# An input front that loads x first and runs image by image, and a gated convolution without GpSimd

### Which function is being tuned?

```python
xn = _layernorm(x)
x = x + _L0_attn_ref(xn, ...) + _L0_ffn_ref(xn, ...)

def _L0_attn_ref(x, ...):
    h = jax.nn.silu(x @ down_w + down_b)
    h = _ttt_linear(h, wq, wk, wv, wo, ...)
    h = _ln(h, ln_w, ln_b)
    return h @ up_w + up_b

def _L0_ffn_ref(x, ...):
    def _twist(x):
        o_r, o_i, p_r, p_i = jnp.split(x, 4, axis=-1)
        return jnp.concatenate([p_r, -p_i, -o_r, o_i], axis=-1)
    gf = _global_net(x.mean(axis=1, keepdims=True), ...)
    out = x
    for _ in range(3):
        tf = _coupling_net(out, ...)
        coupling = 0.1 + adaptive_range * (0.7 * gf + 0.3 * tf - 0.5) * 2.0
        out = out + coupling * _twist(out)
    return out

xn = _layernorm(x)
x = x + _L1_attn_ref(xn, ...) + _L1_ffn_ref(xn, ...)

def _L1_attn_ref(x, ...):
    u = x @ W_x.T + b_x
    g = sigmoid(x @ W_g.T + b_g)
    h = conv(u, conv_w) + conv_b
    u = u * g + h * (1.0 - g)
    ...
```

### What was edited?

In the front, x is loaded before the constants; of these only the identity comes early, the rest with the late weights. ScalarE loads its table for the square root ahead of the data, takes over the normalization (scale and shift) from VectorE and issues five of the small loads. Statistics, scales, transposes and hidden products of different images are interleaved, and the hidden products have eight banks instead of four. The twist, a matrix product and a copy by ScalarE before, becomes two copies of 64 partitions for each image on GpSimd, with the sign folded into the coupling's coefficients. The coupling network's first layer no longer waits for the late weights, and part of the scan's constants is made after the coefficients. In the convolution ScalarE makes the first tap, and VectorE does the difference and the gate that GpSimd did.

```diff
-    tw = np.zeros((P, P))
-    for dst, src, sign in ((0, 2, 1), (1, 3, -1), (2, 0, -1), (3, 1, 1)):
-        for i in range(32):
-            tw[32 * src + i, 32 * dst + i] = sign
-    put("twist", tw)
+    put("sign", np.where((p // 32) % 3 == 0, 1.0, -1.0))
     put("tri", same & (p <= q))
...
             with nc.Block() as block:
                 @block.sync
                 def _(sp):
-                    sp.dma_start(cst[:], const).then_inc(cst_in, 16)
                     for b in range(B):
                         sp.dma_start(xt[:, b * TPB:(b + 1) * TPB, :],
                                      a["L0_attn_x"][b].rearrange("(n p) d -> p n d", p=P)).then_inc(x_in[b], 16)
+                        if b == 1:
+                            sp.dma_start(cst[:, 0:P], const[:, 0:P]).then_inc(cst_in, 16)
+                        if b == 2:
+                            load(sp, down_in, down[:], a["L0_attn_down_w"])
                     for h in range(H):
                         hs = slice(h * F, h * F + F)
                         load(sp, proj_in, w4[:, :, h, 0:F], a["L0_attn_wk"][:, hs].rearrange("(k p) f -> p k f", k=2))
                         load(sp, proj_in, w4[:, :, h, 2 * F:3 * F], a["L0_attn_wq"][:, hs].rearrange("(k p) f -> p k f", k=2))
-                        load(sp, proj_in, w4[:, :, h, 3 * F], col(a["L0_attn_lr_w"][h, 0], 2))
                     load(sp, proj_in, wv[:], a["L0_attn_wv"].rearrange("(k p) f -> p k f", k=2))
-                    load(sp, proj_in, lrb[:], a["L0_attn_lr_b"].partition_broadcast(P))
                     sp.wait_ge(cleared, 2)
+                    load(sp, late_in, cst[:, P:], const[:, P:])
                     load(sp, late_in, wo_raw[:], a["L0_attn_wo"].rearrange("(k p) f -> p k f", k=2))
                     load(sp, late_in, up_raw[:], a["L0_attn_up_w"].rearrange("(k p) f -> p k f", k=2))
...
-                    for dst, name in ((cw1, "cn_w1"), (cw2, "cn_w2"), (gw1, "gc_w1"), (gw2, "gc_w2"), (gw3, "gc_w3")):
+                    for dst, name in ((cw2, "cn_w2"), (gw1, "gc_w1"), (gw2, "gc_w2"), (gw3, "gc_w3")):
                         load(sp, late_in, dst[:], a["L0_ffn_" + name])
...
                     ch = Chain(dve, v_chain)
+                    ch.mark(nc.vector.memset(eps[:], 1e-5))
                     nc.vector.memset(cw3d[:], 0.0).then_inc(cleared, 2)
                     dve.wait_ge(cleared, 2)
 
-                    for b in range(B):
+                    def statistics(b):
...
+
+                    def scales(b):
+                        s = slice(b * TPB, (b + 1) * TPB)
+                        dve.wait_ge(std_done, b + 1)
+                        ch.link(nc.vector.reciprocal(rstd[:, s], std[:, s]))
+                        ch.mark(nc.vector.scalar_tensor_tensor(out=nshift[:, s], in0=mv[:, s, 0], scalar=-1.0,
+                                                               in1=rstd[:, s], op0=ALU.mult, op1=ALU.mult))
+                        scaled_at.append(ch.n)
+
                     def turned_copy(b):
                         dve.wait_ge(xnT_mm, b + 1)
                         ch.mark(nc.vector.tensor_copy(xnT[:, b * L:(b + 1) * L], bank[4 + b][:, :]))
                         turned_at.append(ch.n)
 
-                    for b in range(B):
-                        s = slice(b * TPB, (b + 1) * TPB)
-                        dve.wait_ge(std_done, b + 1)
-                        ch.link(nc.vector.reciprocal(rstd[:, s], std[:, s]))
-                        for i in range(b * TPB, (b + 1) * TPB):
-                            nc.vector.tensor_scalar(xn[:, i, :], xt[:, i, :], mv[:, i, 0:1], rstd[:, i:i + 1],
-                                                    ALU.subtract, ALU.mult).then_inc(xn_done, 1)
-                        if b:
-                            turned_copy(b - 1)
-                    turned_copy(B - 1)
+                    statistics(0)
+                    statistics(1)
+                    scales(0)
+                    statistics(2)
+                    scales(1)
+                    turned_copy(0)
+                    statistics(3)
+                    scales(2)
+                    turned_copy(1)
+                    scales(3)
+                    turned_copy(2)
+                    turned_copy(3)
                     small.append(ch.n)
                     ch = Chain(dve, vc)
                     for n in range(8):
...
                     nc.vector.tensor_scalar(half_b4[:], cb4[:], 0.5, None, ALU.mult).then_inc(v_chain, 1)
                     nc.vector.tensor_scalar(half_gb3[:], gb3[:], 0.5, None, ALU.mult).then_inc(v_chain, 1)
-                    ch.mark(nc.vector.tensor_scalar(beta[:], arange[:], 0.3, None, ALU.mult))
+                    ch.mark(nc.vector.tensor_scalar(beta[:], arange[:], 0.3, con("sign"), ALU.mult, ALU.mult))
...
-                    nc.vector.tensor_tensor(up_bias[:], bank[4][0:D, HD:HD + 1], upb_raw[:], ALU.add).then_inc(biases_read, 1)
...
-                    scan_constants(ch, dve)
                     dve.wait_ge(gc_act, 3)
                     ch.link(nc.vector.tensor_scalar(alpha[:], gf[:], 0.7, None, ALU.mult))
-                    nc.vector.tensor_scalar(alpha[:], alpha[:], arange[:, 0:1], 0.1, ALU.mult, ALU.add).then_inc(coefs_done, 1)
+                    nc.vector.tensor_scalar(alpha[:], alpha[:], arange[:, 0:1], 0.1, ALU.mult, ALU.add).then_inc(vc, 1)
+                    ch.n += 1
+                    dve.wait_ge(vc, ch.n)
+                    nc.vector.tensor_scalar(alpha[:], alpha[:], con("sign"), None, ALU.mult).then_inc(coefs_done, 1)
+                    scan_constants(ch, dve)
...
@@ -418,7 +435,7 @@
                             if cyc:
                                 dve.wait_ge(turn_done, j - B + 1)
                             else:
-                                dve.wait_ge(twisted, b + 1)
+                                dve.wait_ge(twisted, 2 * (b + 1) + 1)
...
-                    pe.wait_ge(cst_in, 16)
-                    for b in range(B):
+                    def turn_x(b):
                         pe.wait_ge(xn_done, TPB * (b + 1))
                         for i in range(TPB):
                             mm = nc.tensor.transpose(bank[4 + b][:, i * P:(i + 1) * P], xn[:, b * TPB + i, :], con("ident"))
                         mm.then_inc(xnT_mm, 1)
+
+                    def hidden(t):
+                        pe.wait_ge(v_chain, turned_at[t])
+                        for m in range(2):
+                            nc.tensor.matmul(bank[2 * t + m][:, :], down[:, m * P:(m + 1) * P], xnT[:, t * 512:(t + 1) * 512],
+                                             start=True, stop=True).then_inc(down_mm, 1)
+
+                    pe.wait_ge(cst_in, 16)
+                    turn_x(0)
+                    turn_x(1)
                     pe.wait_ge(down_in, 32)
-                    for n in range(8):
-                        t, m = divmod(n, 2)
-                        pe.wait_ge(v_chain, turned_at[t])
-                        if n >= 4:
-                            pe.wait_ge(hT_done, n - 3)
-                        nc.tensor.matmul(bank[n % 4][:, :], down[:, m * P:(m + 1) * P], xnT[:, t * 512:(t + 1) * 512],
-                                         start=True, stop=True).then_inc(down_mm, 1)
+                    hidden(0)
+                    turn_x(2)
+                    hidden(1)
+                    turn_x(3)
+                    hidden(2)
+                    hidden(3)
                     pe.wait_ge(w4_done, H)
                     for i in range(PLAIN):
                         for h in range(H):
                             rows_of(i, h)
 
+                    pe.wait_ge(proj_in, loads[proj_in])
+                    for b in range(B):
+                        pe.wait_ge(stage_done[b // 2], b % 2 + 1)
+                        pe.wait_ge(lr_done, 2 * (b % 2) + b // 2 + 1)
+                        first(0, b)
                     pe.wait_ge(late_in, loads[late_in])
                     pe.wait_ge(hT_done, 8)
-                    for b in range(B):
-                        first(0, b)
-                    pe.wait_ge(stage_done[0], 1)
-                    pe.wait_ge(lr_done, 1)
                     for k in range(2):
...
-                    head_constants()
-                    for b in range(B):
-                        if b < 2:
-                            pe.wait_ge(stage_done[1], b + 1)
-                            pe.wait_ge(lr_done, 2 * (b + 1))
-                        else:
-                            pe.wait_ge(twisted, b - 1)
-                        nc.tensor.matmul(bank[6 + b % 2][:, :], con("twist"), xnT[:, cols(b)], start=True, stop=True).then_inc(twist_mm, 1)
                     pe.wait_ge(mean_done, 1)
-                    pe.wait_ge(twisted, 3)
                     nc.tensor.matmul(bank[6][0:64, 0:B], gw1[:], mean[:], start=True, stop=True).then_inc(gc_mm, 1)
-                    pe.wait_ge(biases_read, 4)
                     for b in range(2):
```

(142 more changed lines are left out.)

12 lines of the change are left out of this document (4 added, 8 removed).

### What did one profiled run look like?

One profiled execution on the slowest core, in us unless ns is written; L12 is line 12 of the kernel. 1 busy time (PEld: TensorE's weight loads), 2 busy tenths in 40 slices (PEclk: granted clock), 3 DMA queues, 4 the chain that ended last, 5 costly groups with the idle time before them and its releaser, 6 DMA issues. The chain is left out here.

```text
span 472.3 us, 10322 instructions
## 1 busy us (share of the span) xinstructions
PE 390.9 (83%) x3168; PEld 267.3 (57%) x3168; DVE 302.5 (64%) x1066; ACT 290.2 (61%) x705; POOL 201.0 (43%) x309
## 2 busy tenths in 40 slices
PE   0799999896899999999992499995799487785990
PEld 0453434344677777777771267774444175675890
DVE  4674644513777777877772337877789985374195
ACT  1266958575576667766662346665578962896534
POOL 1001554602588888888874711223526630000013
PEclk9999999998999999999997559999799968897996
DMA  8211123234122222221213340000000000000003
GB/s 229 33 34 45 48 77 89 90 101 134 38 68 70 55 64 61 67 67 52 64 55 106 89 94 0 3 0 1 0 1 0 1 17 8 1 1 1 0 1 89
DMA packets 35355, 23.06 MB, mean 49 GB/s; under 512 B 10478, under 2 KB 35068, under 8 KB 35324
## 3 DMA queue, kind: packets, MB, share of 16 engines
q1 hardware_dynamic: 34908, 22.55, 17.7%
q10 hardware_dynamic: 416, 0.13, 0.1%
HBM read 13.20 MB, written 9.47 MB: 48 GB/s over the span
## 5 line engine op out<-in xcount | busy, mean ns | idle before, releaser
L449 PE MATMUL bank<-w,hT 128*128 128x385 f32 x128 | 45.6, 496 | 0.6 <-ACT stage L577 0.6
L906 ACT ACTIVATE win<-bank 128x384 f32<-128x384 f32 (+1 forms) x124 | 43.1, 398 | 0.0
L835 PE MATMUL bank<-win,wst 128*32 128x128 f32 x1024 | 42.5, 281 | 0.0
L449 PEld LDWEIGHTS bank<-w,hT 128*128 128x128 f32 x128 | 23.2, 189 | 25.0 <-issue 12.7
L1175 ACT ACTIVATE std_<-mv_,cst 128x2 f32<-128x2 f32 (+1 forms) x46 | 13.5, 296 | 37.3 <-DVE mv_ L1155 20.9
L1399 POOL TENSOR_TENSOR win<-win,lng 128x512 f32<-128x512 f32 x2 | 2.5, 1264 | 75.3 <-ACT win L1672 75.3
L835 PEld LDWEIGHTS bank<-win,wst 128*32 128x32 f32 x1024 | 25.2, 110 | 7.8 <-issue 0.2
L1125 POOL TENSOR_TENSOR xn<-xn,out_b 128x128 f32<-128x128 f32 x16 | 7.3, 454 | 46.0 <-ACT xn1T L1191 46.0
L973 POOL TENSOR_SCALAR xh<-raw,bmv,brs 128x128 f32<-128x128 f32 x32 | 25.4, 793 | 3.0 <-DVE brs L1025 2.9
L830 PE MATMUL bank<-win,cst 128*128 128x128 f32 x128 | 25.2, 279 | 0.7 <-DVE grad L1072 0.7
L911 ACT ACTIVATE zstd<-zmv,cst 128x1 f32<-128x1 f32 x32 | 9.4, 294 | 26.4 <-DVE zmv L1049 26.4
(11 more groups left out here) (300 smaller groups left out, 1183.5 us busy)
## 6 DMA issues: line engine op xcount, KB each, us to landing
rows_scratch<-stage SPq DMA_DIRECT2D x32, 192.5 KB
win<-rows_scratch SPq DMA_DIRECT2D x32, 192.5 KB, 2.4
attn_scratch<-ob SPq DMA_DIRECT2D x32, 64.0 KB, 1.5
att<-attn_scratch SPq DMA_DIRECT2D x32, 64.0 KB
xt<-in_L_attn_x SPq DMA_DIRECT2D x4, 256.0 KB, 6.0
out<-win SPq DMA_DIRECT2D x4, 256.0 KB, 2.4
cst<-in_constants SPq DMA_DIRECT2D x1, 535.5 KB, 4.3
w<-in_L_attn_wk SPq DMA_DIRECT2D x2, 128.0 KB, 4.9
```

Source lines behind the costliest of these rows:

```text
L449: mm = nc.tensor.matmul(rows_bank(i, h)[:, 0:RC], hT[:, k, i * P:(i + 1) * P], w4[:, k, h, :], start=(k == 0), stop=(k == 1))
L835: mm = nc.tensor.matmul(dst[32 * b:32 * b + 32, 0:F], v[:, at:at + 2 * K], w_sb[:, state, first_slot(b) + h, :], start=False, stop=(h == 1 ...
L906: nc.scalar.activation(w_sb[:, state, at:at + n, :], bank[b][:, 0:n * F].rearrange("f (h g) -> f h g", h=n), ACT.Copy).then_inc(w_done, 1)
```

### How long did it take before?

| | |
|---|---|
| median of three runs | 475.72 us |
| the profiled execution, its time | 474.07 us |
| its span in the profile | 472.3 us |
| busy in the span: PE, DVE, ACT, POOL | 390.9, 302.5, 290.2, 201.0 us |
| 0 to 46 us (front up to the coupling network): busy PE, DVE, ACT, POOL | 30.91, 26.60, 18.69, 3.24 us |
| 347 to 400 us (convolution and what follows): the same | 41.32, 46.15, 37.83, 20.91 us |

### Faster or slower?

New time over old: 0.9869, so faster.

The changed kernel took 469.48 us, median of four runs (467.8 to 470.45), against 475.77 for the kernel before, run beside it: the ratio is 0.9869, with a 95% interval of 0.9821 to 0.9917. The profiled execution took 470.11 us, its span 468.3 us. The change is faster, by about 6 us where 13.7 were forecast, and the time lies above the range of 456.5 to 467.

A forecast was written before the change was run, and what follows sets the result against it. The first 46 us were taken as bound by a chain, not an engine. Terms of 9 + 2.5 + 5 - 2 us, less 2.5 already contained, gave 12 to 14 us, convolution uncounted: 462 us, range 456.5 to 467.

The forecast's parts named there:

- The front: Start of the kernel, up to the scan: the scan was to start 12 to 14 us earlier.
- x ahead of the constants: Start of the front: loading x first was to bring the first statistics at about 4 us, 2.5 earlier.
- normalization on ScalarE beside the statistics: Front, before the hidden layer: was to let the sigmoids start at about 15 us.
- the twist off the chain: Front, before the global network: four copies of about 0.9 us and 2.26 us idle before them leave, 5 us more.
- The first statistics: Start of the front, on VectorE: estimated at about 4 us, 2.5 earlier.
- the sigmoid's table: Front, ScalarE: the table load started at 21.34 us before; the sigmoids were to start at about 15.
- The hidden layer: Front: was to end near 21 us, about 9 us earlier, the 2.5 for x included.
- eight passes of 0.7 us: End of the hidden layer: eight passes, 0.7 us each, after sigmoids starting at about 15 us, ending it near 21.
- The stretch from there to the global network's first layer: Front, after the hidden layer: 5 us less by the twist, about 2 us back from late small loads.
- Nothing behind the front fills this up: Everything after the front: the scan's earlier start of 12 to 14 us was to be kept.
- between -1 and +1.5 us, I count none of it: Convolution: VectorE's sum near zero, 1.1 us of GpSimd waiting gone, ScalarE about 5 us more; left out of the forecast.
- ScalarE's eight extra passes: Convolution: strongest way to slower, passes of about 0.69 us on its path while late loads hold the front: 481 us.

### Why was the prediction half right?

**The main cause.** The change gained 6.3 us where 13.7 were forecast, because its convolution, which the forecast counted as free, costs about 6 us: with the new front and the old convolution the kernel took 466.1 us, inside the forecast range though above the forecast 462, with the old front and the new convolution 481.83, against 474.48 before. In the traces the second layer's output transposes come 6.3 us later, counted from the layer's start, in both kernels that have the new convolution as it is (119.87 and 119.79 us against 113.52). In the two profiled executions the account closes: 12.8 us won by the front, 2.5 lost ahead of the second layer, 6.3 lost in it, 4.0 left at the end (468.3 against 472.3 us). That the medians differ by 6.3 lies within the spread of the executions (473.4 to 475.86 us before, 467.8 to 470.45 after).

**The front: right.** The forecast had the scan start 12 to 14 us earlier, by x ahead of the constants, normalization on ScalarE beside the statistics and the twist off the chain. It started 12.8 us earlier (104.04 against 116.84 us). The first statistics came at 4.46 us (4 forecast) and the sigmoid's table at 15.51 (15). Two terms were off, and it is luck that they evened out. The hidden layer ended 5.8 us earlier (24.7 instead of 30.5 us) where 9 were forecast: the forecast let eight passes of 0.7 us begin where the table load begins, but the load takes 1.28 us, and from the first sigmoid to the last pass it took 7.86 us in both kernels, ScalarE's waits for VectorE included. The stretch from there to the global network's first layer shrank by 7.2 us (6.3 instead of 13.6) where 3 were forecast.

**"Nothing behind the front fills this up": partly wrong.** Of the 12.8 us, 2.5 were lost between the scan's start and the second layer, in code that the change does not touch. The scan, from its first VectorE pass to its last `grad`, took 134.4 us instead of 133.0, and in the changed kernel's trace the granted clock was 0.53 from 110 to 113 us, where it was 1.00 before; the stretch between scan and second layer took 85.0 instead of 84.0. It is not tied to the new front: with the new front and the old convolution the scan took 132.9, with the old front and the new convolution 134.5. It comes and goes between kernels whose scan is the same. Each of these is one profiled execution, though, and the one with the front alone was the fastest of four (462.31 us; the others 464.81 to 468.06, at lower granted clocks).

**The convolution, "between -1 and +1.5 us, I count none of it": the step that failed.** The forecast summed VectorE's passes, and that sum was right: the second tap fell from 1,193 to 746 ns and the two new passes took 0.69 us each, so VectorE's own work hardly changed. What was missing is what the new order does to the other engines. Three costs came from it, and none of them lies in the passes that the forecast summed.

1. The gates of the experts. The new program ends the first two units, with their passes for difference, gate and sum, before it starts the gates; these began 12.1 instead of 9.2 us after the layer's start. ScalarE, which needs them for its exponential, idled 3.83 us (1.76 before), TensorE then 3.38 us, and behind this gap TensorE ran at a granted clock of 0.50 and 0.65 (1.2 GHz for all or most of the stretch, of 2.4) where it had run at 1.00. VectorE got that back as a wait of 3.22 us for TensorE (0.37 before) and came to its transposes 2.9 us later than before, counted from the layer's start. With the gates first and the buffers four deep the gap, the half clock behind it and this wait were gone, and the kernel took 467.1 us.
2. ScalarE's logarithms. They ended after VectorE's transposes, which cost VectorE 2.1 us. The forecast had named ScalarE's eight extra passes (6.5 us) as the risk. They alone did not make the wait: with the gates first it went as well, with the eight passes still on ScalarE. But they used up the slack, since the logarithms were then done only 0.4 us before VectorE came to them, where it was 2.6 us in the kernel before.
3. GpSimd's clearing of 128 x 4096. It starts when the logarithms end. Before, VectorE was then in its transposes, which took 3.75 us beside the clearing and 3.70 without it. Now VectorE came to a short pass with a scalar operand at the same moment, and that took 3.22 us; with the clearing held back it took 0.18. The Trainium skill, SBUF — State Buffer, section "Who interferes with whom", counts `tensor_scalar`, the kind of this pass, among those that can contend with GpSimd for a shared pair of ports, and says that whoever issues first has the pair for the whole instruction; the trace agrees, since the clearing began first (378.12 against 378.44 us) and the pass ended 0.03 us after it (381.66 against 381.63 us).

Up to the coefficient `lna`, the first result behind all three, they add up to 7.5 us (58.44 instead of 50.97 us after the layer's start). With the gates first, the buffers four deep and the clearing held back it came after 51.55 us, so nothing else of size is behind it.

**Why less than 7.5 us reached the end.** Between the coefficient and the second addition of experts the changed kernel won 1.6 us back (16.2 instead of 17.8 us). Its gated products ran at full clock (1.00 from 390 to 398 us), while the kernel before lost part of them to half clock (0.54 from 395.9 to 399.4). What differs is on which products the half clock fell. In the changed kernel it fell on the eight products of the experts' first layer that come ahead of them, which took 5.53 us instead of 3.89, and that cost nothing: the gate rows behind them wait for VectorE and start 6.55 to 6.63 us after them at either clock, in all seven kernels without idle products. With the clearing held back the coefficient came 2.8 us sooner, the eight ran at full clock, and the half clock fell on the gate rows and gated products, behind a gap of 2.71 us (0.50 for 6 us): nothing was won (470.0 us). With three idle products in front of the gate rows the gated products ran at 1.00, but there the half clock had again fallen on the eight, and the idle products held the gate rows back by about 1.3 us; that they helped is not shown. The Trainium skill, TensorE: Matmul & The Clock Gate, section "HAM oscillation — how this bites in real kernels", describes such a return to half clock behind waits of TensorE for DMA of about 3 to 5 us; the traces here agree for waits on other engines: 0.50 behind a gap of 3.38 us, and also behind one of 2.71 us, which is shorter than the page's waits.

What stays open: what decides when the scan meets half clock and on which products it falls behind a gap, whether idle products can keep the clock up, and which share of the first cost the order has and which the depth of the buffers.

### What carries over to other kernels?

Moving passes from one engine to another is not costed by the sum of the passes alone: look at what the receiving engine does next for others, here the gates that ScalarE and through it TensorE waited for. When an engine becomes free earlier or later, check which instruction of its neighbour now meets a GpSimd instruction, and where TensorE's idle gaps fall. Half clock behind a gap costs time only where something waits for the products that meet it: here the same half clock cost nothing on the products of the experts' first layer and up to 3.2 us on the gated ones. Two independent changes in one diff should be timed apart; here the front alone measured 466.1 us, less than both together at 469.5, though the intervals of the two ratios overlap.

### What did the runs show of the hardware that was not expected?

- A VectorE pass of 128 x 32 took 3.22 us beside a GpSimd clearing of 3.51 us, and 0.18 us without it, while a VectorE transpose of 128 x 2048 took 3.75 us beside the clearing and 3.70 without. Two passes with two operands of 128 x 32 and 128 x 2 just ahead took 0.19 and 0.15 us, although the clearing had begun. Other `tensor_scalar` passes of 128 x 32 that met a clearing ended 0.03 to 0.04 us after it as well: 2.85 us long with the gates first, 0.60 in the kernel before, and 1.77 beside the clearing of 128 x 2048 at the start of the second layer with the gates first.
- Behind gaps of 2.71 and 3.38 us TensorE was granted 0.50 (1.2 GHz); with the gates first it met half clock again behind a gap of 1.18 us (0.57 from 387.9 to 391.9 us). The same gate rows and gated products took 8.85 us (389.47 to 398.32) at first half and then full clock, and 5.64 us at full clock, both in the changed kernel (392.28 to 397.92) and with three idle products ahead of them (388.61 to 394.25).
